# Row maxima and values turned on VectorE and placed by DMAs, in an attention and feed-forward kernel

### Which function is being tuned?

```python
# x: (4, 1024, 256); 16 query heads, 2 key/value groups, head size 16; hidden size 1024
xn = layernorm(x)
q, k, v = xn @ wq + bq, xn @ wk + bk, xn @ wv + bv      # q and k get rotary positions
scores = einsum('bqhd,bkhd->bhqk', q, repeat(k, 8)) * hd**-0.5
attn = softmax(scores) ; out = einsum('bhqk,bkhd->bqhd', attn, repeat(v, 8))
hidden = silu(xn @ W1.T) * (xn @ W3.T)
return x + (out @ wo + bo) + fwht(hidden) @ W2.T        # fwht: Walsh-Hadamard transform over 1024
```

### What does the change do?

- The MT and VT entries go from TensorE. VectorE reduces the unit maxima twice (as float32 and as a rounded part), subtracts, and turns both parts together with its own transpose, which works in blocks of 32 by 32; eight DMAs then place the blocks in the rows of `qh`. These three steps stand behind a set's last unit and the two units after it.
- The values are turned in blocks of 32 by 32 into the unused partitions 96 to 127 of `kv`, and eight DMAs place them in `vb`, which is now one tensor of both groups.
- Chunks 4 to 7 of block 0's up-projection move from periods 0, 1, 4, 7 to 4, 6, 8, 10 of iteration 0. The second half of W1 and W3 is loaded, rounded and split later in the opening.
- The orders of TensorE, ScalarE and VectorE inside the periods are written anew; the kinds of period with an MT or VT behind them are gone.

```diff
-LATER = (0, 1, 4, 7)
+LATER = (4, 6, 8, 10)
...
 def extra_entry(i, p):
     if p == turn_at(i) + 1 and i + 2 < NBLK:
         return ("Q2", i + 2), 0
-    if p == 2:
-        return ("MT", i, 0, 1), 1
-    if p == (3 if i > 0 else 4) and i + 2 < NBLK:
-        return ("VT", i + 2), 1
-    if p == 6:
-        return ("MT", i, 1, 0), 1
-    if p == 10:
-        return ("MT", i, 1, 1), 1
-    if p == 14 and i + 1 < NIT:
-        return ("MT", i + 1, 0, 0), 1
     return None
...
         elif kind in ("DN", "DNo"):
+            scores(0)
             first(0)
-            scores(0)
             first(1)
             sums_before()
             scores(1)
             own(0)
             first(1)
-            own(1)
             scores(2)
-            own(2)
+            own(1, 2)
             first(1)
             scores(3)
             own(3)
             sums(i, 2 * p)
...
+        elif kind == "Nos":
+            first(0)
+            first(0)
+            first(0)
+            scores(0)
+            scores(1)
+            scores(2)
+            first(0)
+            sums_before()
+            scores(3)
+            sums(i, 2 * p)
...
-        negmax = [sb(f"negmax{n}", [P, QB, NMAX]) for n in range(2)]
-        mturned = [sb(f"mturned{f}", [NMAX, MROWS, P], F32R) for f in range(QB)]
+        negmax = [sb(f"negmax{f}", [P, NMAX]) for f in range(QB)]
+        mparts = [sb(f"mparts{f}", [P, MROWS, NMAX], F32R) for f in range(QB)]
+        mturned = [sb(f"mturned{f}", [P, VW]) for f in range(QB)]
...
+            def place_values(m):
...
+                for n in range(P // VW):
+                    for g in range(NG):
+                        sp.dma_start(vb[b % 2][VW * n:VW * (n + 1), g, BT * half:BT * (half + 1), 0:HD],
+                                     src[:, n, :, g * HD:(g + 1) * HD]).then_inc(v_in[half], 16)
...
             def place_maxima(i, a, f):
-                sp.wait_ge(*freed(("MT", i, a, f)))
-                for r in range(ROWT):
+                sp.wait_ge(m_turned, 4 * i + 2 * a + f + 1)
+                for b in range(P // VW):
                     for c in range(MROWS):
-                        to = GRP * r + SROWS + c
-                        sp.dma_start(qh[2 * a + f][to:to + 1, :, :].bitcast(F32).rearrange("a h (t n) -> a (h t) n", n=P),
-                                     mturned[f][r * PAIRS * HT:(r + 1) * PAIRS * HT, c, :].bitcast(F32)
-                                     ).then_inc(mrows_in[2 * a + f], 16)
+                        to = qh[2 * a + f][SROWS + c:P:GRP, :, :].bitcast(F32).rearrange("r h (t b q) -> r (h t) b q", t=HT, q=VW)
+                        at = VW * b + NMAX * c
+                        sp.dma_start(to[:, :, b, :], mturned[f][at:at + NMAX, :]).then_inc(mrows_in[2 * a + f], 16)
...
             swap_keys(1)
-            load_weights(1)
             store_queries(0)
...
             load_queries(0, 0, 1)
+            load_weights(1)
             store_turned(1)
             place_maxima(0, 0, 0)
+            place_values(0)
+            place_values(1)
...
             weights_hi(0)
-            weights_hi(1)
...
             for c in range(EARLY):
                 gate_early(c)
+                if c == 2:
+                    weights_hi(1)
...
             def values(m):
...
+                kv = turning(m)[1][0]
+                dve.wait_ge(*freed(("Q2", m)))
+                nc.vector.transpose(kv[96:P, :], kv[64:96, :]).then_inc(v_turned, 1)
...
+            def combine(i, a, f, step):
...
+                    nc.vector.tensor_reduce(negmax[f][:, :], src, AX.X, ALU.min).then_inc(m_comb, 1)
+                    nc.vector.tensor_reduce(mparts[f][:, 0, :], src, AX.X, ALU.min).then_inc(m_comb, 1)
+                if step == 1:
+                    dve.wait_ge(m_comb, 2 * (n + 1))
+                    nc.vector.tensor_tensor(mparts[f][:, 1, :], negmax[f][:, :], mparts[f][:, 0, :].bitcast(F32),
+                                            ALU.subtract).then_inc(m_parts, 1)
+                if step == 2:
...
+                    nc.vector.transpose(mturned[f][:, :], mparts[f][:, :, :].bitcast(F32).rearrange("p c n -> p (c n)")
+                                        ).then_inc(m_turned, 1)
...
-                if kind == "MT":
-                    i, q, f = a
-                    pe.wait_ge(m_comb, 4 * i + 2 * q + f + 1)
-                    m = pe.transpose(bank[0:NMAX, 0, 0:P], negmax[q][:, f, :], ident[:, :])
...
-                if kind == "VT":
-                    pe.wait_ge(*freed(("Q2", a[0])))
-                    for t in range(BT):
-                        m = pe.transpose(bank[:, 0, t * VW:(t + 1) * VW], turning(a[0])[1][0][64:96, t * P:(t + 1) * P],
-                                         ident[64:96, 64:96])
```

More of the change, by code:

```diff
@@ L124, in kind_of @@
         return main[0] + "z"
-    if i == 0 and p < 2:
-        return main[0] + "st"[p]
-    turned = extra and extra[0][0] in ("MT", "VT") or i == 0 and main[0] == "QK"
+    turned = i == 0 and main[0] == "QK"
     return main[0] + ("x" if turned else "") + ("o" if p % 4 == 0 and main[0] != "XT" else "")
@@ L170, in walk_iteration @@
             first(1)
-            own(2, 3)
+            own(2)
+            scores(2)
+            own(3)
             first(1)
-            scores(2)
             sums(i, 2 * p)
@@ L191, in walk_iteration @@
             sums(i, 2 * p)
+        elif kind in ("WO", "WOo"):
+            scores(0)
+            first(1)
+            scores(1)
+            own(0)
+            scores(2)
+            first(1)
+            own(1, 2, 3)
+            sums_before()
+            first(1)
+            first(0)
+            scores(3)
+            sums(i, 2 * p)
         elif kind == "XT":
             first(1)
+            scores(0)
             own(0, 1)
-            scores(0)
+            sums_before()
             scores(1)
-            sums_before()
             first(0)
+            scores(2)
             first(1)
-            scores(2)
             scores(3)
@@ L206, in walk_iteration @@
             first(1)
+            scores(1)
             first(0)
+            first(1)
+            scores(2)
+            sums_before()
+            own(0, 1, 2, 3)
+            first(1)
+            scores(3)
+            sums(i, 2 * p)
+            extra()
+        elif kind is None:
+            first(0)
+            scores(0)
+            scores(1)
+            first(1)
+            sums_before()
+            scores(2)
+            first(0)
+            first(1)
+            scores(3)
+            sums(i, 2 * p)
+        elif kind == "QKx":
+            scores(0)
+            first(1)
             scores(1)
@@ L210, in walk_iteration @@
             sums_before()
-            scores(3)
             first(1)
[L213 to L224, removed]
+            own(0, 1)
             sums(i, 2 * p)
@@ L227, in walk_iteration @@
             first(1)
-        elif kind in ("UPx", "UPxo"):
+            own(2, 3)
+            first(1)
+            extra()
+        elif kind == "Nos":
+            first(0)
+            first(0)
+            first(0)
             scores(0)
+            scores(1)
+            scores(2)
             first(0)
-            first(1)
             sums_before()
+            scores(3)
+            sums(i, 2 * p)
+        elif kind == "Not":
+            first(0)
+            scores(0)
             scores(1)
-            own(0)
+            first(0)
             scores(2)
             first(1)
-            own(1, 2)
-            first(1)
-            own(3)
+            scores(3)
+            first(0)
+            sums_before()
             sums(i, 2 * p)
[L241 to L244, removed]
+        elif kind == "DNz":
             scores(0)
@@ L361, in walk_opening @@
+            own(2, 3)
 def walk_opening(piece, weights2):
-    for kind, m in (("XT", 0), ("Q2", 0), ("XT", 1), ("QK", 0), ("Q2", 1), ("QK", 1), ("VT", 0), ("VT", 1)):
+    for kind, m in (("XT", 0), ("Q2", 0), ("XT", 1), ("QK", 0), ("Q2", 1), ("QK", 1)):
         for k in range(PIECES[kind]):
@@ L491, in build @@
         had = osum[:, 0:2 * P]
-        w13_raw = hid[1][:, :, :].rearrange("p (c h) t -> p c (h t)", c=KC)
+        w13_raw = [hid[1][:, KC * n:KC * (n + 1), :] for n in range(2)]
         wqkv_raw = hid[0][:, 0:2, :].rearrange("p c t -> p (c t)")[:, 0:DC * QKV].rearrange("p (c n) -> p c n", c=DC)
@@ L547, in build @@
         xnt_hi = sem("xnt_hi")
+        v_turned = sem("v_turned")
+        v_in = [sem(f"v_in{n}") for n in range(2)]
         kr_in = [sem(f"kr_in{n}") for n in range(2)]
@@ L672, in rotate_keys @@
         def rotate_keys(engine, vec, m):
-            v, r, h = turning(m)[1]
-            tab = tabk_b1 if m == 1 else tabk_sb[:, :, :]
+            v, r, h = (t[0:64, :] for t in turning(m)[1])
+            tab = (tabk_b1 if m == 1 else tabk_sb[:, :, :])[0:64, :, :]
             engine.wait_ge(*swapped(m))
@@ L789, in swap_keys @@
```

(116 more changed lines are left out.)

129 lines of the change are left out of this document (31 added, 98 removed).

### Where does the old version spend its time?

How to read it: one execution, slowest core, us unless ns; L and a number is a source line. 1 busy time by engine, 2 the same in 40 slices (tenths; PEclk the granted TensorE clock), 3 DMA queues, 4 the chain that set the end, 5 groups by cost and what they waited for, 6 DMA issues and landing times.

```text
span 1123.8 us, 19515 instructions
## 1 busy us (share of the span) xinstructions
PE 1043.1 (93%) x7636; PEld 554.5 (49%) x7636; DVE 775.5 (69%) x902; ACT 706.8 (63%) x1336; POOL 346.7 (31%) x300
## 2 busy tenths in 40 slices
PE   4888989999999999999999999999999999999997
PEld 3553434544554445644555445544555444544444
DVE  5785576767776677767777677766777767776733
ACT  4255664747766577666776577665775667566773
POOL 4453630044310634125320633207330222102310
PEclk9996997999999999999999999999999999999999
DMA  8850261411342240511333133521105103410001
GB/s 229 200 162 1 83 135 44 88 47 57 84 97 70 96 117 17 118 57 48 93 68 96 53 104 73 106 69 50 48 9 116 33 25 85 97 31 16 11 7 48
DMA packets 62380, 84.02 MB, mean 75 GB/s; under 512 B 16376, under 2 KB 31608, under 8 KB 62288
## 3 DMA queue, kind: packets, MB, share of 16 engines
q1 hardware_dynamic: 60736, 80.74, 28.5%
q10 hardware_dynamic: 1552, 2.03, 0.6%
HBM read 54.97 MB, written 22.51 MB: 69 GB/s over the span
## 4 chain that ended last, share of the span: by engine, by line
PE 75%; DVE 9%; ACT 8%; issue 3%; DMA 3%; SPq 1%; POOL 0%; DVEq 0%; POOLq 0%; ACTq 0%
PE ps L1629 18%; PE ps L1572 16%; PE ps L1616 15%; PE ps L1523 12%; PE ps L1584 8%; DVE negpart L1357 6%; ACT work L1114 5%; PE ps L1501 3%; PE ps L1538 3%; ACT hid_p L1103 1%; DMA xn<-in_x 1%; DMA xf<-xn_parts 1%; PE ps L1544 1%; DMA qk_parts<-qe 1%; DVE y L1339 1%
## 5 line engine op out<-in xcount | busy, mean ns | idle before, releaser
L1357 DVE TENSOR_REDUCE negpart<-ps 128x2 f32<-128x1024 f32 x512 | 617.7, 1222 | 265.3 <-PE ps L1523 263.9
L1114 ACT ACTIVATE work<-ps 128x512 f32<-128x512 f32 x1024 | 550.9, 605 | 257.9 <-PE ps L1616 254.8
L1616 PE MATMUL ps<-qh,kb 50*128 50x512 f32 x1024 | 278.5, 460 | 27.6 <-ACT work L1114 27.4
L1629 PE MATMUL ps<-work,vb 128*32 128x512 f32 x2048 | 279.0, 617 | 1.1 <-ACT work L1114 1.0
L1523 PE MATMUL ps<-kb,qh 48*128 48x512 f32 x1024 | 249.8, 451 | 18.7 <-DVE negpart L1357 9.6
L1616 PEld LDWEIGHTS ps<-qh,kb 50*128 50x128 f32 x1024 | 124.1, 188 | 228.1 <-ACT work L1114 177.5
L1572 PE MATMUL ps<-xf,w_p 64*128 64x512 f32 x1536 | 211.7, 398 | 2.5 <-ACT hid L1099 1.6
L1523 PEld LDWEIGHTS ps<-kb,qh 48*128 48x128 f32 x1024 | 105.0, 188 | 125.6 <-DVE negpart L1357 78.2
L1572 PEld LDWEIGHTS ps<-xf,w_p 64*128 64x128 f32 x1536 | 145.8, 186 | 38.2 <-ACT hid L1099 4.7
L970 POOL TENSOR_TENSOR hid_p<-hid,hid_p 128x512 fp32r<-128x512 f32 x64 | 82.3, 1286 | 241.2 <-ACT hid_p L1103 241.2
L966 POOL TENSOR_TENSOR hid<-hid 128x512 f32<-128x512 f32 x60 | 77.1, 1285 | 123.2 <-DVE hid L1329 118.9
(11 more groups left out here) (126 smaller groups left out, 494.7 us busy)
## 6 DMA issues: line engine op xcount, KB each, us to landing
xf<-xn_parts SPq DMA_DIRECT2D x32, 512.0 KB, 7.7
qh<-qk_parts SPq DMA_DIRECT2D x192, 64.0 KB, 3.3
xn_parts<-xt SPq DMA_DIRECT2D x14, 512.0 KB, 3.4
y<-in_x SPq DMA_DIRECT2D x8, 512.0 KB, 4.9
attnt<-osum SPq DMA_DIRECT2D x124, 32.0 KB, 2.0
recips<-recip_rows SPq DMA_DIRECT2D x120, 32.0 KB, 1.8
xn<-in_x SPq DMA_DIRECT2D x7, 512.0 KB, 5.2
qk_parts<-qe SPq DMA_DIRECT2D x14, 256.0 KB, 2.6
```

Of the source, the lines that this page charges most:

```text
L1114: nc.scalar.activation(prob[(ITSTEPS * i + j) % NPROB][:, h, :], ps[:, 4 + u % 3, :], ACT.Exp, scale=SCALE).then_inc(exp_done, 1)
L1357: nc.vector.tensor_reduce(negpart[a][:, f, :, h, t, e], two(slot), AX.X, ALU.max, negate=True).then_inc(ring_free[slot], 1)
L1616: pe.matmul(ps[:, 4 + u % 3, :], kb[i % 2][rows, kt * P:(kt + 1) * P], qh[2 * a + f][rows, h, :], start=True, stop=True).then_inc(s2_done, 1)
L1629: m = pe.matmul(ps[VW * h:VW * (h + 1), 7, :], vb[b % 2][g][:, kt, :], prob[(ITSTEPS * i + j) % NPROB][:, h, :], start=(kt == 0), stop=(kt ...
```

### What were the times without the change?

| | us |
|---|---|
| median of 3 runs | 1125.93 |
| the profiled execution | 1125.57 |
| its span in the profile | 1123.8 |
| TensorE matmuls busy (PE) | 1043.1 (93%) |
| TensorE weight loads busy (PEld, overlaps PE) | 554.5 (49%) |
| VectorE busy (DVE) | 775.5 (69%) |
| ScalarE busy (ACT) | 706.8 (63%) |
| GpSimd busy (POOL) | 346.7 (31%) |
| chain that ended last | PE 75%, DVE 9%, ACT 8%, issue 3%, DMA 3% |
| DMA | 84.02 MB, 62380 packets, 28.5% of 16 engines on the SyncE queue |
| mean granted clock of TensorE | 0.977 |

### Did it help?

The edit saved 3.6% of the run time.

| | before | after |
|---|---|---|
| median, us | 1124.07 (4 runs, 1119.78 to 1128.74) | 1085.3 (4 runs, 1084.17 to 1087.93) |
| ratio | | 0.9643, 95% interval 0.9602 to 0.9683 |
| profiled execution / its span, us | 1125.57 / 1123.8 | 1084.31 / 1081.2 |
| TensorE busy, us | 1043.1 | 1016.7 |
| VectorE busy, us | 775.5 | 775.6 |

What follows compares the result with a forecast made beforehand. The prediction took TensorE to set the kernel's end. Gains of 9.6 us (transposes), 2 us (PSUM slot waits) and 3 us (clock in the opening) summed to 14.6 us, giving 1111 us, range 1098 to 1122.

Steps and rivals of the forecast that it cites:

- whatever leaves TensorE shortens the kernel nearly one for one: Middle of the run, TensorE busy 135.39 of 140 us: work removed from it shortens the kernel, unless a new wait comes.
- 9.6 of the 14.6 us: Direct gain on TensorE: 6.7 us from 32 transposes of maxima plus 2.9 us from eight blocks' values transposes.
- the other engines leave TensorE little to wait for: Middle of the run: TensorE, busy 135.39 of 140 us, hardly waits for other engines, so it sets the end.
- 2 us for waits round the PSUM slots: Each transpose also takes a PSUM slot from the score units; removing the waits that go with it gains 2 us.
- half of the second stretch of low clock: Opening, granted clock 0.76, 6.7 us lost: spreading block 0's chunks over periods 4 to 10 recovers perhaps 3 us.
- VectorE's new work was even: VectorE swaps a cast and a subtraction for a second reduction, subtraction and transpose: about even, and it has slack.
- the small DMAs brought hardly a wait: DMAs placing maxima and values land later, but a set's last unit precedes its scores by some 16 us: no wait.
- The feared side: Periods 0 and 1: TensorE awaits exponentials, clock loss 10.6 us, maxima's DMAs 6 us, about 1132 us; chance of slower 0.08.

### Why was the prediction right in direction and wrong in size?

- **The main cause.** Most of the gain came from the order of the periods that had a transpose of maxima or values on TensorE (the sequence of their pieces, and the PSUM slots that these take), and not from the time that the transposes held TensorE. With the transposes moved to VectorE and DMAs and nothing else changed, the kernel took 1126.25 us against 1125.42 (ratio 1.0015, 0.9967 to 1.0062), and a steady iteration 129.69 us against 129.77. With the new opening, the transposes moved, new orders elsewhere, but the old order in the transposes' periods, it took 1113.81 us; the full change, which differs in the order of those periods alone, took 1085.3 us. That is 28.5 of the 38.8 us (some 27 by the ratios).
- **The step that failed: "whatever leaves TensorE shortens the kernel nearly one for one".** It was read from the busy share, 135.39 of 140 us, and gave 9.6 of the 14.6 us. The transposes held TensorE for 1.20 us in an iteration, and with them alone gone 0.08 us came back. In the up-projection periods the trace shows why: a transpose of the maxima held TensorE for 0.21 us, but it stood behind the end of an up-projection chunk, where the next chunk had to wait until ScalarE and VectorE had emptied the PSUM slot of the last one. Without the transpose the next chunk started 1.48 us after the same point instead of 1.54. The rows of matmuls list no idle time there, since a matmul counts as busy to its modelled end (the pair of scores in the hole has 0.50 us, and the chunk starts 0.48 us behind its start); the chunk's weight load lists 0.29 us of waiting for VectorE. The Trainium skill, Perfetto Trace Analysis, Identifying the Most-Contended Engine, says that TensorE's matmul busy share is not a good measure of how close a kernel is to roofline, because matmuls are pipelined. The trace agrees with the warning: 93% busy, and no gain from less work; the hand-over as the reason is this trace's, not the page's.
- **The listed waits were no better a guide than the busy share.** The prediction said that the other engines leave TensorE little to wait for. Before the change the score matmuls waited 27.4 us for the exponentials, 71 times, and after it 7.7 us. But with the new opening and orders and the transposes kept the wait was already down to 11.7 us, and the kernel still took 1116.41 us.
- **The term that was missing: the orders.** The prediction gave 2 us for waits round the PSUM slots and nothing for orders, though the change wrote them anew. The new orders without the move were worth little (opening and new orders with the transposes kept: 1116.41 us against 1120.62 for the opening alone); the move without new orders was worth nothing; the move with nothing but the old ordinary order in most of the transposes' periods gave 1101.45 us, 19.2 us under the opening alone; the new orders everywhere, those of the remaining transposes' periods with them, gave the last 16.2 us.
- **TensorE's time counts again in the new orders.** With transposes that nothing needs put back into the kernel after, it took 1104.23 us, 18.9 more, and a steady iteration 1.82 us more for 1.20 us of hold. So "one for one" was too high for the old orders and too low for the new ones.
- **The opening and the low clock.** Forecast were 3 us, half of the second stretch of low clock. With the opening changed alone that stretch (granted clock 0.76) went to 1.00, the first (0.62) to 0.82, and iteration 0 ended 14.06 us earlier. But low clock came back in the iterations behind it, and the timed runs gave 4.8 us (ratio 0.9961, 0.9915 to 1.0007). That interval runs from no gain to 9.6 us: it holds the 3 us, and does not show that the term was right.
- **What held.** VectorE's new work was even (busy 775.5 us before, 775.6 after), and the small DMAs brought hardly a wait: 2.4 us in three places. Two of them stand in iterations 1 and 2, which took 126.41 and 126.25 us against 125.36 for iteration 4.
- **The feared side.** The prediction feared that TensorE would wait for the exponentials in the first periods of iteration 0, which lost their chunks. It did wait there, for VectorE's reduction of the score units (once 3.5 us), and its clock was low from 28 to 112 us (0.79, 0.87, 0.80; before the change 0.94, 0.96, 0.62). It still ended iteration 0 15.23 us earlier.

Three points stay open. Whether the transposes could have stood on TensorE within the ordinary order was not tried: it is shown that their periods' old order was the cost, not that no better one existed with them. Sequence and PSUM slots were changed together: in the up-projection periods the old order puts one score unit into the chunk's own slot, ahead of it, and the ordinary order puts all four into the other, and no run tells the two apart. And how the last 28.5 us split between the up- and down-projection periods and the two output-projection periods was seen in the quarters of an iteration only (0.91 and 1.11 us for the two quarters with one up-projection period each, 1.85 us for the two that hold the rest), not timed by itself.

### What carries over to other kernels?

Before counting work taken from a busy engine as gain, look at what releases the instruction behind it: if that is a hand-over of a buffer through other engines, the work stands in a hole, and its removal may be worth little by itself. What it can be worth is the order that was laid round it; compare stretches with and without it, and rewrite those. Take stretches long enough that a shifted border does not count as cost: from sums to sums an up-projection period with a transpose seemed to cost 8.97 us against some 7.3 to 7.9, but the ordinary order took only 0.53 us from it and the one behind it. And time a removal alone before fitting orders: here either half alone showed little or nothing.

### What did the runs show of the hardware that was not expected?

- In the kernel after, between matmuls of half the rows, a transpose over all rows cost TensorE 0.42 us, twice the 0.21 us from its start to the next: 0.11 and 0.10 us more went to its neighbours. Behind the sums, which use all rows too, one added 0.05 us up to the next sums (2.11 against 2.06 us). The places repeat: from sums to sums one added 0.39 to 0.42 us at the two places of each of iterations 1 to 5 in the up-projection, and 0.05 to 0.07 us behind the sums. In the kernel before, a pair of scores behind the sums took 0.34 us with a transpose between (404.15 - 403.81) and 0.33 us without (666.91 - 666.58).
- The same kernel, before the change, took 1130.06 us in an execution with a mean granted clock of 0.975 and 1118.84 us in one with 0.985. The stretches of low clock stood elsewhere in each kernel's trace (168 to 196 us before, 224 to 252 us with the opening changed alone). Iterations at full clock and without a late DMA repeat within some 0.1 us (129.72, 129.73, 129.77 for iterations 2 to 4 before), and are the better yardstick for what a change does to the order of work.
